# Moving the next chunk's product from the end of a chunk to its middle, in two weight-building stages

## The diff under test

In both generators the call `umult(c + 1)` goes from the end of the loop body to right behind `expand(c + 1)`, which issues the spreading DMAs of the next chunk. For gate/up this is behind the 4th of 8 masked copies of chunk c, for down behind the 5th of 8. The waits of `umult` stay the same: on the spreading DMAs of its chunk and on the last masked copy of chunk c-1.

```diff
--- before.py
+++ after.py
@@ -449,6 +449,7 @@
                             f"ws{cw % 4}")
                         if w == 0 and c + 1 < NGCH:
                             expand(c + 1)
+                            umult(c + 1)
                     if c + 2 < NGCH:
                         if c >= 2:
                             sch.wait("G", evmark[(c - 2) * 8 + 7])
@@ -456,8 +457,6 @@
                             "G", MSK[(c + 2) % 4][:, :],
                             wgm_gu_d[:, (c + 2) * GCH:(c + 3) * GCH],
                             f"gm{(c + 2) % 4}")
-                    if c + 1 < NGCH:
-                        umult(c + 1)
                 while True:
                     yield
             return gen()
@@ -583,8 +583,6 @@
                             "G", MSK[(c + 2) % 4][:, :],
                             wgm_dn_d[:, (c + 2) * DCH:(c + 3) * DCH],
                             f"dm{(c + 2) % 4}")
-                    if c + 1 < NDCH:
-                        umult(c + 1)
                 while True:
                     yield
             return gen()
```

## What the kernel has to compute

```python
def spline_reconstruct(control_points, out_size, in_size):
    n = out_size * in_size
    idx, f = _catmull_rom_grid(control_points.shape[0], n)
    p0, p1, p2, p3 = (control_points[idx[k]] for k in range(4))
    f2 = f * f
    f3 = f2 * f
    w = 0.5 * (2.0*p1 + (p2-p0)*f + (2.0*p0-5.0*p1+4.0*p2-p3)*f2
               + (3.0*p1-p0-3.0*p2+p3)*f3)
    return w.reshape(out_size, in_size)
...
gate_w = spline_reconstruct(gate_cp, 8192, 2048)
up_w = spline_reconstruct(up_cp, 8192, 2048)
down_w = spline_reconstruct(down_cp, 2048, 8192)
inter = silu(x @ gate_w.T) * (x @ up_w.T)
y = inter @ down_w.T
```

## The kernel as it stood

| what | value |
|---|---|
| time, two runs | 4346.67 and 4443.89 us (median 4395.28) |
| the profiled execution's own time | 4327.63 us |
| its span, slowest core | 4326.1 us (all cores 4299.3 to 4326.1) |
| gate/up products `Ug` | 64, first at 26.7, last at 662.8 us |
| down products `Ud` | 32, first at 2292.3, last at 2715.4 us |
| busy over the span | TensorE 68%, VectorE 33%, ScalarE 21%, GpSimd 12% |

### Its profile

One profiled execution on the slowest core, in us unless ns is written; L12 is line 12 of the kernel. 1 busy time (PEld: TensorE's weight loads), 2 busy tenths in 40 slices (PEclk: granted clock), 3 DMA queues, 4 the chain that ended last, 5 costly groups with the idle time before them and its releaser, 6 DMA issues.

```text
span 4326.1 us, 41712 instructions; the slowest of 8 cores (4299.3 to 4326.1 us)
## 1 busy us (share of the span) xinstructions
PE 2960.0 (68%) x12832; PEld 1172.8 (27%) x12832; DVE 1440.7 (33%) x1876; ACT 925.8 (21%) x1519; POOL 531.6 (12%) x968
## 2 busy tenths in 40 slices
PE   3444442599997776776912332599999929999895
PEld 0111111344443111111400000244443314444332
DVE  5666676422222334343074555301100040011002
ACT  3444443000000343342113333200000020000001
POOL 5555550000000000000002222000000000000000
PEclk9999999999998777787955555699999959999997
DMA  8898894454442000002449999444434444443344
GB/s 164 199 204 197 194 205 147 88 75 77 77 78 75 24 26 30 27 22 39 67 163 149 178 174 169 149 151 156 150 113 136 136 145 164 149 156 136 112 136 141
DMA packets 346408, 538.51 MB, mean 124 GB/s; under 512 B 44208, under 2 KB 259248, under 8 KB 331568
## 3 DMA queue, kind: packets, MB, share of 16 engines
q1 hardware_dynamic: 226768, 397.55, 26.7%
q0 software_dynamic: 119424, 138.29, 22.7%
HBM read 405.40 MB, written 134.22 MB: 125 GB/s over the span
## 4 chain that ended last, share of the span: by engine, by line
PE 52%; DMA 21%; DVE 18%; issue 4%; ACT 2%; POOL 2%; DVEq 1%; SPq 0%; ACTq 0%; POOLq 0%
PE pq L687 13%; PE pgE L1079 10%; PE puE L1085 10%; DMA di<-dct 7%; PE pdE L1128 6%; DMA wdsb<-wbuf_d 5%; DVE gwo L443 4%; DMA gi<-gct 4%; PE pav L226 3%; PE prow L222 3%; PE po L901 3%; PE psc L822 3%; DVE rs L857 2%; DVE colsb L236 2%; POOL gi L160 1%
## 5 line engine op out<-in xcount | busy, mean ns | idle before, releaser
L1079 PE MATMUL pgE<-x2f,wgsb 128*128 128x512 bf16 x2048 | 778.9, 380 | 13.8 <-DMA wusb<-wbuf_u 13.8
L1085 PE MATMUL puE<-x2f,wusb 128*128 128x512 bf16 x2048 | 778.6, 380 | 0.0
L687 PE MATMUL pq<-x2T,wq 128*128 128x512 bf16 x2560 | 555.2, 380 | 14.5 <-DMA wq<-wqkvT 14.5
L422 PE MATMUL pguA<-Ug,atsb 16*128 16x512 bf16 x512 | 267.5, 598 | 392.7 <-DVE Ug L387 319.8
L1128 PE MATMUL pdE<-actsb,wdsb 128*128 128x512 bf16 x2048 | 464.1, 383 | 54.8 <-DMA wdsb<-wbuf_d 54.2
L443 DVE CAST_PREDICATED gwo<-gm,pguA 128x512 bf16<-128x512 uint8 x512 | 353.8, 691 | 164.5 <-ACT gwo L438 118.3
L551 PE MATMUL pdnA<-Ud,atsb 16*128 16x512 bf16 x256 | 133.7, 597 | 354.4 <-DVE Ud L519 319.9
L438 ACT CAST gwo<-pguB 128x512 bf16<-128x512 f32 x512 | 300.3, 586 | 339.8 <-PE pguB L422 280.0
L1100 DVE TENSOR_TENSOR actsb<-silsb,puE 128x512 bf16<-128x512 bf16 x128 | 88.1, 688 | 815.9 <-ACT silsb L1095 815.9
L687 PEld LDWEIGHTS pq<-x2T,wq 128*128 128x128 bf16 x2560 | 251.0, 98 | 318.5 <-issue 18.1
L833 ACT ACTIVATE pT<-psc 128x512 bf16<-128x512 f32 x384 | 229.3, 597 | 327.8 <-PE psc L822 324.2
(11 more groups left out here) (82 smaller groups left out, 2289.2 us busy)
## 6 DMA issues: line engine op xcount, KB each, us to landing
wgsb<-wbuf_g SPq DMA_DIRECT2D x128, 512.0 KB, 3.5
wusb<-wbuf_u SPq DMA_DIRECT2D x128, 512.0 KB, 4.4
wdsb<-wbuf_d SPq DMA_DIRECT2D x128, 512.0 KB, 3.7
gi<-gct POOLq DMA_DIRECT2D x512, 64.0 KB, 5.7
wbuf_g<-gwo SPq DMA_DIRECT2D x64, 512.0 KB, 10.9
wbuf_u<-gwo SPq DMA_DIRECT2D x64, 512.0 KB, 12.7
wbuf_d<-dwo SPq DMA_DIRECT2D x32, 1024.0 KB, 20.5
wq<-wqkvT POOLq DMA_DIRECT2D x24, 1024.0 KB, 10.4
```

The lines of the kernel that those rows point to most:

```text
L422: t.matmul(pp[:, :], at_sb[u_:u_ + 16, :], U[b][u_:u_ + 16, cc:cc + 512], start=True, stop=True, tile_position=(u_, 0)))
L687: t.matmul(pq[bi][:, :], wq[(o // 2) % 2][:, h * 256 + (o % 2) * 128: h * 256 + (o % 2) * 128 + 128], x2T[:, h * S + g * 512:h * S + g * 5 ...
L1079: t.matmul(pg[bi][:, :], wg[o % 4][:, h * 128:h * 128 + 128], x2f[:, h * 512:h * 512 + 512], start=(h == 0), stop=(h == 15)))
L1085: t.matmul(pu[bi][:, :], wu[o % 4][:, h * 128:h * 128 + 128], x2f[:, h * 512:h * 512 + 512], start=(h == 0), stop=(h == 15)))
```

## On the chip

Run time stayed within half a per cent, down by 0.29%.

The ratio of the changed kernel to the kernel before is 0.9971, 95% interval [0.9959, 0.9984]: about 12.6 us faster at a level near 4340 us (0.0029 x 4340), with 7 to 18 us as the interval. The ratio compares undisturbed executions only; their fastest took 4324.04 us before and 4313.59 us after. The profiled executions took 4327.63 and 4325.86 us, so a single one doesn't show the difference.

A forecast was written before the change was run, and what follows sets the result against it. VectorE was taken to set the pace, with DMA transfers nearly as much a limit. Gains of 32 us in gate/up and 10 us in down, 42 us of some 4335, gave 4293 us, range 4240 to 4350 us.

The forecast's parts named there:

- a bubble of 1.71 us a chunk: VectorE's idle time after each product while TensorE and ScalarE make the first block; at most 109 us over 64 gate/up chunks.
- the 163 us forecast for VectorE alone: Most the move could win if VectorE alone set the pace: 109 us in gate/up plus 54 in down.
- the DMA transfers would take most of it back: DMA engines, 89% busy at 199 GB/s in gate/up, nearly limit too; down's bubble mostly becomes waiting for spreading DMAs.
- The gate/up term: Gate/up stage: 0.5 us won per chunk, 32 us over 64 chunks.
- the 216 GB/s of an 18.6 us stretch: Gate/up DMA rate where two chunks run without a stall, 91% busy; at it a chunk would take about 9.3 us.
- the down term: Down stage: 0.3 us won per chunk, 10 us over 32 chunks, most of the bubble turning into DMA waits.
- The way to the other side: Late transfers hold up copies, 3.1 us in some 15 gate/up and 20 down chunks; near 4440 us; over 2% slower: 0.06.

## Review

### Why the prediction was right in direction and wrong in size

The forecast was 4293 us, 42 us faster than some 4335 us, in a range of 4240 to 4350 us. The kernel became 12.6 us faster (ratio 0.9971, interval 0.9959 to 0.9984), a third of that.

**That the move removes a bubble of 1.71 us a chunk: right.** In the changed kernel VectorE goes from the product (1.23 us) straight to eight masked copies (6.25 us), and 91.3 of 118.3 us of bubble disappeared in gate/up. With the spreading DMAs left out in both orders, the move was worth 102 us in gate/up (593.3 to 491.2 us) and 50 us in down (326.6 to 276.8 us), 152 us, close to the 163 us forecast for VectorE alone.

**That the DMA transfers would take most of it back: right, and by more than forecast.** Where VectorE waited 53.1 us for the spreading DMAs in gate/up and 124.7 us in down (means over the cores), it waited 135.5 and 178.4 us after. By these waits the net gain in gate/up was some 10 us and in down nothing.

**The step that failed: 0.5 us won per gate/up chunk, 32 us, and 0.3 us per down chunk, 10 us.** Measured by the waits of one core in each kernel it was 11.8 us over 64 chunks, 0.2 us each, and nothing in down. The gate/up term was sized by taking the 216 GB/s of an 18.6 us stretch, against 199 GB/s on average, as a rate that could be held, and the down term was given 0.3 us with no rate behind it. The higher rate wasn't there to be had: over 100 us the changed kernel moved 201 GB/s instead of 199 at the same share, 0.89. Slices of 16 us of the kernel before went up and down between 158 and 224 GB/s, so 216 was a good moment. That the sum nonetheless lies within the stated range is due to the width of the range, which holds the time of the kernel before as well.

**The main cause of the small gain** is how late the SBUF-to-SBUF spreading transfers land: in the changed kernel 15.5 us from the first issue for a gate/up chunk to its last landing, and 22.3 us for a down chunk (medians over all cores). Half of them read a few rows of control points in four neighbouring partitions four times over. That it is these transfers is shown by leaving them out: the changed kernel took 0.9301 of the time of before, and both stages ran at VectorE's pace, while all HBM loads, masks and stores went on. That the repeated reads make them slow is supported from two sides. With their number, sizes and destinations kept and the second tile read from the same few rows too, the kernel took 1.1045 of the time of before, a gate/up chunk 3.2 us longer and a down chunk 7.5 us, with 112 and 224 KB more read from partitions 0 to 3. And with masks and loads left out, two in five of the spread's 8 KB packets in the down stage took over 2 us, where a third took 0.31 us. The test in the other direction, the same spread from rows further apart, is missing.

**Rivals.** HBM bandwidth is out: with the spread gone, the down stage moved 215 GB/s at a share of 0.79, against 169 GB/s at 0.91 with it. All bytes counting alike is out: leaving out masks won 37 and 18 us, not the 75 and 90 us of their share of the bytes; leaving out loads too brought down from 430.2 only to 401.4 us. Too short a look-ahead is out in part. With one more spread and load buffer each in the changed kernel nothing was gained (1.0019), but loads then landed later (14.3 us against 11.8) and GpSimd's list waited for them, about 214 us in gate/up, so the lead of the whole chain from load to product hardly grew. With masks and loads left out, the down stage ran at the pace of the loop through two spread buffers (25.1 us for two chunks). How much a longer lead of the whole chain would win wasn't measured.

**The way to the other side**, copies held up behind a late product, some 110 us: it didn't come. The late product does hold up copies, and ScalarE waited 101 us for late stores in gate/up, but the kernel became faster, so that costs less than the bubble saved; how much wasn't measured by itself. Where the spread sets the pace alone, in the down stage without masks and loads, the two orders took 401.4 us (new) and 399.2 us (old), so there holding up the copies costs nothing that can be seen.

**What stays open.** The 12.6 us of the timed runs fit the waits of one core (11.8 us), which may be chance: by mean stage length gate/up became 4.7 us shorter (640.1 to 635.4) and down 3.5 us longer (426.7 to 430.2), within a scatter of 15 to 22 us between cores. Whether the repeated reads are slow by the partitions alone or in part by the form of the transfer wasn't separated.

### What to carry to other kernels

Before an idle gap on the pacing engine is priced, check what else is nearly as late: a gap of 1.71 us a chunk was worth 152 us once the spreading transfers were left out, and 12.6 us with them in place. A transfer that replicates a few rows within SBUF should be judged by the partitions that it reads as well as by its bytes; here the next thing worth changing is the source of that spread (rows further apart, or fewer repeated reads), which wasn't tried. Follow the loop through a pair of buffers (issue, landing, use, next issue): an engine's order can only help where the engine is in the slowest loop. And look at long stretches for a rate that holds: one of two chunks can be a good moment.

### What the runs showed of the hardware that was not expected

The busy share of the DMA engines isn't a measure of room. The down stage was held by the same spreading transfers at 0.91 and 169 GB/s, at 0.79 and 119 GB/s with masks and loads left out, and, with both spread tiles read from the same few rows, at this:

```profile
2500.00:3000.00 500.00, 107.97 (x358) 23.58 (x358) 175.36 (x200) 103.86 (x178) 91.73 (x167) 0.50 0.79 106
```

Without the spread the same stage ran free at 0.79 and 215 GB/s. One share, twice the rate.

Slow transfers of one queue delay those of another. The stores of gate weights, the same 512 KB each time, landed after 6.4 us without the spread, 12.6 us with it and 18.6 us with both its tiles from the same few rows, and the 1 MB stores of down weights after 4.9, 21.4 and 35.7 us. By the Trainium skill, DMA: Bandwidth & Descriptors, section Back-pressure in remote DMA, stalled writes also stall the source engine's other queues. That page speaks of writes to another core; the landing times here look alike for transfers within one core.
